# All embedding rows gathered once at the start into a DRAM scratch and reloaded per sequence, with part of the set-up moved behind the first sequence's work

## Chip, cores and metric

One core of a Trainium2 chip. The metric is the device time of one launch in microseconds, for 64 sequences of 256 tokens; the output is a [16384, 128] matrix in f32.

## What is computed

The reference passes token ids through three stages, all at width 128:

1. **Tower.** `emb[ids] + pos`, then two reversible layers of hashed attention and a feed-forward part. Only the parts that survive in the kernel matter here: a first FFN (LayerNorm, 128 to 512, GELU, back to 128), then a LayerNorm, queries and keys in 8 heads with 4 hash rounds, bucket numbers by the largest rotation, a stable sort of the 256 tokens into 4 chunks of 64, softmax attention over a token's chunk and the one before, the output projection, and a second FFN.
2. **Linear attention.** Four projections with a batch norm folded in and a ReLU, keys times values per head, 0.125 as scale.
3. **Product-key experts.** Per token and head, the best 8 of 128 sub-keys in each of two halves, the best 8 of their sums, hence 64 expert numbers per token in a table of 16384 rows. For each expert: `gelu(z . down_row) * gate`, times the `up_row`, summed over the 64.

```
x = emb[ids] + pos                      # (64, 256, 128)
h = tower(x);  h2 = h + linear_attention(h)
q = z @ Wq.T + bq                       # 8 heads, two halves of 64
idx, score = top8(q1 @ K1.T  (+)  q2 @ K2.T)
out = h2 + sum_k softmax(score)_k * gelu(z . w_down[idx_k]) * w_up[idx_k]
```

## The kernel before

**Tiling.** A sequence is two tiles of 128 tokens, tokens on the partitions. The experts of a sequence are 128 gathers (2 tiles x 64 experts), in 8 groups of 16. One gather is one indirect DMA issued by GpSimd (POOL): 128 table rows of 1 KB (a down row and an up row), one per token, into one slot of the `ring`. The ring holds 4 groups: group g writes place g % 4 and has to wait until TensorE has used what was there (`slots_free`, signalled by `experts(g - 4)`).

**Order of the work.** The order on every engine is written out by hand and held together by semaphores. Each pass of the loop works on two sequences at a time, or three: `head(it)` and `tail(it)` do the expert groups of sequence `it` and weave in the attention, the second FFN, the linear attention and the choice of experts of `it + 1` (in `head`), and the embedding, first FFN, projections and bucket numbers of `it + 2` (in `tail`).

- **POOL** (L388 to L395) issues the gathers of groups 0 to 2 of sequence `it`, then the two embedding gathers of sequence `it + 2` (`gather_embeddings`, L366, L370), then those of groups 3 to 7. The embedding gathers wait for `ids_ready`. The expert gathers of a tile wait for `index_ready[t]`, the signal of the copy at L1113. The last two sequences (62 and 63) have no embedding gathers.
- **VectorE (DVE)** writes `ids_now` for `it + 2` at the start of `head` (`ids_ahead`, L914), does the dot products `dots(g)` (L1140), each half group after a wait for its gathers, and the small work of the tower. In `head` it goes: `dots(4)`, second FFN, `dots(5)` up to row 9, `linear_attention` (L1048), the rest of `dots(5)`, `linear_attention_out` (L1052), `finish(0)` (L1152, which waits for the sum of groups 0 to 3 on TensorE), then the top-8 searches (L1064, L1069), `choose`, `mark`, `sum_numbers` (L1108), `hand_over_numbers(0)` (L1113: `x_index`, tile 0, of `it + 1`). `tail` starts with `embed(it + 2)` (L917), which waits for the embedding rows.
- **ScalarE (ACT)** moves transposed data out of PSUM, does GELU and exponentials, and scales the up rows (L751).
- **TensorE (PE)** does the projections and `experts(g)` (L596), the sum of a group's scaled rows. In `head`, `experts(3)` stands behind the linear attention of `it + 1`; in `tail`, `experts(6)` stands behind the first FFN and the projections of `it + 2`.
- **SP** issues the loads of the start and the store of each finished tile (L348).

**The start.** SP issues 11 loads with one semaphore and 8 small ones for the rotations (L339); POOL clears `rot_sb` and issues four weight loads (L360 to L363). VectorE waits for all 11 loads, wraps and clamps the token ids (L852 to L855), TensorE turns them so that a tile's ids stand on the partitions (L402), and VectorE copies them to `ids_col`. The two engines and ScalarE then fold the batch norm into the weights, the first layer's bias into `pos_sb` (L879), multiply `Wq` with the sub-keys into `key_x` (L424) and its bias into `key_bias` (L430, and three casts and two subtractions on VectorE, L889 to L892). Only after that is `ids_now` written and sequence 0 embedded. Set-up data lies in the ring, which is empty at that time.

Of the kernel before, what the change touches and what calls it, by code (L numbers as in the profile page):

```python
# [35 lines left out]
P = 128  # L36
# [63 lines left out]
def build(nc, ids, emb, pos, vecs, consts, b2, wqk, wv, wo, rots, w1, w2, wblk, wq, keysT, table, out):  # L100
    batches = ids.shape[0] // TILES
    vocabulary = emb.shape[0]
    with ExitStack() as ctx:
# [13 lines left out]
        ids_rows = sb("ids_rows", [P, P], I32)  # L117
        ids_col = sb("ids_col", [P, P], I32)
# [22 lines left out]
        ids_now = sb("ids_now", [P, TILES], I32)  # L141
# [70 lines left out]
        ids_f, ids_wrap, first_bias, first_value, w_v0, w_o0 = (ring[:, 0, n, 0, :] for n in range(6))  # L212
        wq_rows, key_rows = (ring[:, 3, 4 * n:4 * n + 4, :, :].rearrange("p a b d -> p (a b) d") for n in range(2))
        key_bias_f = ring[0:3, 3, 8:16, :, :].rearrange("p h c e -> p h c e")
        wblk_rows, wblk_scaled = (ring[:, n, 0:2, :, :].rearrange("p a b d -> p (a b) d") for n in (1, 2))

        masked_flat = masked_v[:, :, :, :, :].rearrange("p t h c v -> p (t h c v)")
        choice = masked_flat[:, 0:ROWS * CAND].rearrange("p (c n) -> p c n", c=CAND)
# [21 lines left out]
        loaded = sem("loaded")  # L240
        tensor_loaded = sem("tensor_loaded")
        zeroed = sem("zeroed")
        rots_loaded = sem("rots_loaded")
        ids_wrapped = sem("ids_wrapped")
        setup_scaled = sem("setup_scaled")
        setup_psum = sem("setup_psum")
        setup_read = sem("setup_read")
        setup_keys = sem("setup_keys")
# [3 lines left out]
        ids_ready = sig("ids_ready", 1)  # L252
        emb_here = sig("emb_here", 16 * TILES)
# [59 lines left out]
        LOADS = 0  # L313

        @block.sync
        def _(sp):
            nonlocal LOADS

            def load(to, of):
                nonlocal LOADS  # L320
                sp.dma_start(to, of).then_inc(loaded, 16)
                LOADS += 1

            load(ids_rows[0:ids.shape[0], :], ids)
            load(cst[:, :], consts)
            load(vec[:, :], vecs)
            load(pos_sb[:, :, :], pos[0, 0:SEQ, :].rearrange("(t p) d -> p t d", p=P))
            load(b2_row[:, :], b2.rearrange("(a l) d -> a (l d)", a=1))
            load(w_qkv[:, 0:P], wqk[1])
            load(w_qkv[:, P:2 * P], wv[1])  # L330
            load(w_v0[:, :], wv[0])
            load(w_o0[:, :], wo[0])
            load(w_o1[:, :], wo[1])
            load(wblk_rows[:, :, :], wblk.rearrange("w o i -> o w i"))
# [10 lines left out]
            def store(it):  # L345
                for t in range(TILES):
                    sp.wait_ge(out_ready.sem, out_ready.at(it, t + 1))
                    sp.dma_start(out[bass.ds(it * SEQ + t * P, P), :], out_rows[:, t, :]).then_inc(stored[t].sem, 16)  # L348

            with sp.Fori(0, batches - 1) as i:  # L350
                store(i)
            store(batches - 1)
# [4 lines left out]
        def _(pool):  # L357
            pool.memset(rot_sb[:, :, :], 0.0).then_inc(zeroed, 1)

            pool.dma_start(w1_sb[:, :, :, :], w1.rearrange("l d (c f) -> d l c f", f=P)).then_inc(tensor_loaded, 16)  # L360
            pool.dma_start(w2_sb[:, :, :, :], w2.rearrange("l (c f) d -> f l c d", f=P)).then_inc(tensor_loaded, 16)
            pool.dma_start(wq_rows, wq.rearrange("(h n) d -> n h d", h=HEADS)).then_inc(tensor_loaded, 16)
            pool.dma_start(key_rows, keysT.rearrange("f (h e) -> f h e", h=HEADS)).then_inc(tensor_loaded, 16)  # L363
            pool.sem_inc(slots_free.sem, RING)

            def gather_embeddings(it):  # L366
# [982 lines left out]
```

## Time and profile before

| | us |
|---|---|
| median of 3 runs | 10931.88 |
| lowest, highest | 10925.62, 10944.32 |
| span of the profiled execution (first to last instruction) | 10942.2 |
| POOL busy | 8067.1 (74%) |
| VectorE busy | 8329.3 (76%) |
| TensorE busy, mean granted clock | 6671.8 (61%), 0.745 |
| ScalarE busy | 3855.3 (35%) |
| DMA | 1098.56 MB, mean 100 GB/s |

The three times are those of whole launches. The profiled execution's own launch time is not listed apart; its span of 10942.2 us lies inside the three, 2.1 us below the highest. The span runs from the first to the last instruction. Busy shares are means over a start of some 200 us, which is mostly set-up and the first sequence's tower, and 64 sequences after it.

### The profile page before, as it was taken

What the parts mean: (1) busy time and instruction counts of PE and PEld (TensorE: products, weight loads), DVE (VectorE), ACT (ScalarE), POOL (GpSimd) and SP (SyncE); (2) the same over time, 40 slices, a digit from 0 to 9 for tenths busy, and PEclk for the clock granted to TensorE, in tenths of its full rate; (3) what the DMA queues carried; (4) which work ended last, traced back from release to release, by engine and by line L of the source; (5) the groups of instructions that cost most, each with busy time, mean ns of one, the idle gap of its engine ahead of it and who ended that gap; (6) DMA issues with size and microseconds to landing.
All of it is one profiled execution on the core that took longest, in us unless ns stands there. A gap on an engine that the chain in (4) does not pass through costs nothing.

```text
span 10942.2 us, 119040 instructions
## 1 busy us (share of the span) xinstructions
PE 6671.8 (61%) x20046; PEld 3859.1 (35%) x20046; DVE 8329.3 (76%) x41188; ACT 3855.3 (35%) x10954; POOL 8067.1 (74%) x8329
## 2 busy tenths in 40 slices
PE   4566666665666666666666666666666666666663
PEld 3333333333333333333333333333333333333331
DVE  6777787787777777877877778778777777787784
ACT  1333333333333333333333333333333333333332
POOL 2777777777777777777777777777777777777777
PEclk7777777777777777777777777777777777777776
DMA  1333333333333333333333333333333333333333
GB/s 39 102 103 102 103 101 102 103 101 102 102 102 102 102 102 103 101 102 103 102 102 103 102 103 101 102 103 101 102 102 102 102 102 102 103 102 102 102 102 98
DMA packets 419437, 1098.56 MB, mean 100 GB/s; under 512 B 136161, under 2 KB 154210, under 8 KB 418914
## 3 DMA queue, kind: packets, MB, share of 16 engines
q0 software_dynamic: 397888, 1084.76, 34.7%
q1 hardware_dynamic: 21026, 9.45, 0.3%
q14 instruction: 515, 4.22, 0.1%
q8 instruction: 8, 0.13, 0.0%
HBM read 1085.28 MB, written 8.39 MB: 100 GB/s over the span
## 4 chain that ended last, share of the span: by engine, by line
POOL 46%; DVE 22%; issue 18%; PE 9%; DMA 2%; DVEq 2%; ACT 1%; POOLq 0%; SPq 0%; ACTq 0%; PEldq 0%
POOL ring L383 45%; DVE half_i L1069 5%; DVE half_s L1064 3%; PE ps_mix L596 3%; DVE ring L1140 2%; DMA ring<-table,x_index 2%; DVE best_p L1095 1%; DVE expert L1108 1%; POOL emb_rows L370 1%; PE ps_wide L477 1%; DVE masked_v L1104 1%; DVEq L833 1%; PE ps_wide L444 1%; DVE best_s L1089 1%; PE ps_pair L571 1%
## 5 line engine op out<-in xcount | busy, mean ns | idle before, releaser
L383 POOL DMA_INDIRECT ring<-table,x_index x8192 | 7939.0, 969 | 2722.0 <-issue 2462.5
L596 PE MATMUL ps_mix<-ring,cst 128*128 128x512 f32 x4096 | 2425.4, 751 | 801.4 <-ACT ring L751 801.4
L1140 DVE SCALAR_TENSOR_TENSOR ring<-ring,x_expert 128x128 f32<-128x128 f32 x8192 | 1838.2, 287 | 1149.0 <-DMA ring<-table,x_index 1144.3
L751 ACT ACTIVATE ring<-ring,value 128x128 f32<-128x128 f32 x8192 | 2452.7, 388 | 559.2 <-DVE value L1147 559.2
L596 PEld LDWEIGHTS ps_mix<-ring,cst 128*128 128x128 f32 x4096 | 983.9, 249 | 2039.2 <-issue 1151.6
L438 PE MATMUL ps_tr<-cst,xhat 128*128 128x128 f32 x512 | 155.3, 400 | 1430.8 <-DVE xhat L905 1430.8
L518 PE MATMUL ps_wide<-masked_v,weights 128*128 128x272 f32 x4096 | 1006.3, 400 | 27.6 <-DVE picked L1012 23.6
L518 PEld LDWEIGHTS ps_wide<-masked_v,weights 128*128 128x128 f32 x4096 | 760.8, 191 | 288.3 <-DVE picked L1012 117.9
L1140 DVE DVE_READ_ACCUMULATOR ring<-ring,x_expert 128x1 f32 x8192 | 668.2, 82 | 0.0
L438 PEld LDWEIGHTS ps_tr<-cst,xhat 128*128 128x128 f32 x512 | 70.7, 186 | 1560.8 <-DVE xhat L905 1537.2
L1016 DVE TENSOR_REDUCE hashed<-picked 128x136 f32<-128x544 f32 x512 | 548.1, 1071 | 46.7
L746 ACT ACTIVATE gelu<-dot 128x16 f32<-128x16 f32 x512 | 107.8, 211 | 1281.8 <-DVE ring L1140 1281.1
L682 ACT ACTIVATE xT<-ps_tr,vec 128x256 f32<-128x256 f32 x192 | 108.2, 563 | 1246.3 <-PE ps_tr L438 1246.3
L1012 DVE TENSOR_TENSOR picked<-ps_wide,own 128x272 f32<-128x272 f32 x1024 | 400.4, 432 | 98.9 <-PE ps_wide L518 98.9
L571 PE MATMUL ps_pair<-bqT,kv_diag 128*128 128x256 f32 x128 | 77.6, 710 | 616.8 <-DVE kv_diag L1048 616.8
L716 ACT ACTIVATE weights<-ps_pair 128x512 f32<-128x512 f32 x512 | 284.3, 595 | 413.0 <-PE ps_pair L489 408.7
L444 PE MATMUL ps_wide<-xT,w_sb 128*128 128x256 f32 x1024 | 371.4, 525 | 83.9 <-ACT xT L682 83.9
L982 DVE SCALAR_TENSOR_TENSOR below<-ps_tr,probe 96x256 f32<-96x256 f32 x896 | 375.6, 419 | 59.1 <-PE ps_tr L496 0.8
L489 PE MATMUL ps_pair<-qT,kT 32*128 32x256 f32 x2048 | 376.7, 418 | 55.7 <-ACT weights L716 55.7
L680 ACT ACTIVATE xT<-ps_tr 128x256 f32<-128x256 f32 x128 | 49.0, 383 | 864.6 <-PE ps_tr L438 864.6
L587 PE MATMUL ps_pair<-key_x,xT 128*128 128x256 f32 x1024 | 351.1, 488 | 0.0
L587 PE MATMUL ps_wide<-key_x,xT 128*128 128x256 f32 x1024 | 334.6, 469 | 0.0
(208 smaller groups left out, 10719.8 us busy)
## 6 DMA issues: line engine op xcount, KB each, us to landing
ring<-table,x_index POOLq DMA_INDIRECT x8192, 2.9
out<-out_rows SPq DMA_DIRECT2D x128, 64.0 KB
emb_rows<-emb,ids_now POOLq DMA_INDIRECT x128, 3.4
w_sb<-w POOLq DMA_DIRECT2D x2, 512.0 KB, 6.2
ring<-wq POOLq DMA_DIRECT2D x1, 512.0 KB, 8.3
ring<-keysT POOLq DMA_DIRECT2D x1, 512.0 KB, 9.0
ring<-wblk SPq DMA_DIRECT2D x1, 256.0 KB
cst<-consts SPq DMA_DIRECT2D x1, 174.5 KB
```

Source lines behind the costliest of these rows:

```text
L383: pool.indirect_dma_start(out=ring[:, g % RING, s, :, :].rearrange("p a d -> p (a d)"), out_offset=None, in_=table, in_offset=bass.Indirec ...
L444: mm = pe.matmul(ps_wide[0][:, c * SEQ:(c + 1) * SEQ], w1_sb[:, layer, c, :], xT[:, :], start=True, stop=True)
L489: mm = pe.matmul(ps_pair[n % 2][:, t * SEQ:(t + 1) * SEQ], kT[rows, n // 4, t * P:(t + 1) * P], qT[rows, n // 4, :], start=True, stop=True)
L518: mm = pe.matmul(pv_bank(head, t)[:, 0:MASKED], weights[:, head, kt, t * P:(t + 1) * P], masked_v[:, kt, head, :, :].rearrange("p c v -> p ...
L587: mm = pe.matmul(halves_bank(n)[:, t * 2 * EXPERTS:(t + 1) * 2 * EXPERTS], xT[:, t * P:(t + 1) * P], key_x[:, n, :, :].rearrange("p c e -> ...
L596: mm = pe.matmul(ps_mix[:, :, :], ident, ring[:, g % RING, 4 * n:4 * n + 4, 1, :], start=(first and n == 0), stop=(g % (GROUPS // TILES) = ...
L751: ins = act.activation(ring[:, g % RING, s, 1, :], ring[:, g % RING, s, 1, :], ACT.Copy, scale=value[:, g % RING, s:s + 1])
L982: dve.scalar_tensor_tensor(below[:, :], keys, 0.5 / (1 << bit), probe[:, 0:1].to_broadcast([3 * ORDERS, SEQ]), ALU.mult, ALU.is_lt, accum_ ...
L1012: ins = dve.tensor_tensor(picked[:, head % 2, t, :, :], pv_bank(head, t)[:, 0:MASKED].rearrange("p (c v) -> p c v", v=VC), own[:, t, HASHE ...
L1016: dve.tensor_reduce(hashed[:, head, :, :, :].rearrange("p t r v -> p (t r) v"), picked[:, head % 2, :, :, :].rearrange("p t (r c) v -> p ( ...
L1069: ins = dve.max_index(half_i[:, t, n, half, :], half_s[:, t, n, half, :], view[:, t, half, :])
L1140: ins = dve.scalar_tensor_tensor(row, row, 1.0, x_expert[:, t, :], ALU.mult, ALU.mult, accum_out=dot[:, g % 2, s:s + 1])
```

## The change

The embedding rows of all 64 sequences are gathered at the start. The first two tiles go straight to `emb_rows`; the other 126 go to slots of the ring, 16 tiles to each half of a ring place. SP copies each half, once its gathers have landed, to a DRAM scratch `emb_all` [128, 128 tiles, 128]. POOL waits for all eight copies before its first expert gather. In the loop, SP loads the two tiles of sequence `it + 2` from the scratch into `emb_rows`, between the stores of tile 0 and tile 1 of sequence `it`; POOL's loop is 64 equal passes of 128 gathers. The ids arrive already turned (the host passes `x.reshape(128, 128).T`), so the turn on TensorE goes away, and `ids_now` and `ids_ahead` with it.

The start is put in another order. Loads have a semaphore per purpose; the four weight loads are issued by ScalarE instead of POOL. `setup_first` (the bias in `pos_sb`, `b2`) comes before `embed(0)`. `setup_block` (batch norm, transposed weights) comes behind sequence 0's first FFN on TensorE, and `setup_keys` (`key_x` and the bias products) behind its queries and keys. The bias products are read by ScalarE behind the first two heads' exponentials, and split into bf16 parts by VectorE behind `half_sums(0)`. Set-up data lies in `masked_v` and `rot_abs` instead of the ring.

```diff
-        ids_now = sb("ids_now", [P, TILES], I32)
+        slot_tiles = GROUP * 2
+        emb_slots = [ring[:, n, :, :, :].rearrange("p a b d -> p (a b) d") for n in range(RING)]
+        emb_all = nc.dram_tensor("emb_all", (P, TILES * batches, P), F32, kind="Internal").ap()
...
+        halves_kept = [(n, max(n * GROUP, TILES), min((n + 1) * GROUP, TILES * batches))
+                       for n in range(2 * RING) if n * GROUP < TILES * batches]
...
         @block.sync
-            load(ids_rows[0:ids.shape[0], :], ids)
-            load(cst[:, :], consts)
...
+            sp.dma_start(ids_rows[:, :], ids).then_inc(ids_loaded, 16)
+            sp.dma_start(vec[:, :], vecs).then_inc(first_loaded, 16)
...
+            def keep_embeddings(n, first, last):
+                sp.wait_ge(emb_gathered[n], 16 * (last - first))
+                sp.dma_start(emb_all[:, first:last, :], emb_slots[n // 2][:, first - n // 2 * slot_tiles:last - n // 2 * slot_tiles, :]
+                             ).then_inc(emb_kept, 16)
+
+            def load_embeddings(it):
+                sp.wait_ge(y1_made.sem, y1_made.at(it - 1, 1))
+                sp.dma_start(emb_rows[:, :, :], emb_all[:, bass.ds(it * TILES, TILES), :]).then_inc(emb_here.sem, 16)
+
+            keep_embeddings(*halves_kept[0])
+            sp.wait_ge(emb_kept, 16)
+            load_embeddings(1)
+            for half in halves_kept[1:]:
+                keep_embeddings(*half)
+            sp.wait_ge(emb_kept, 16 * len(halves_kept))
+            with sp.Fori(0, batches - 2) as i:
+                store(i, 0)
+                load_embeddings(i + 2)
+                store(i, 1)
...
         @block.gpsimd
-            pool.dma_start(w1_sb[:, :, :, :], w1.rearrange("l d (c f) -> d l c f", f=P)).then_inc(tensor_loaded, 16)
...
+            pool.wait_ge(ids_ready, 1)
+            for t in range(TILES):
+                pool.indirect_dma_start(
+                    out=emb_rows[:, t, :], out_offset=None, in_=emb,
+                    in_offset=bass.IndirectOffsetOnAxis(ap=ids_col[:, t:t + 1], axis=0)).then_inc(emb_first, 16)
+            for n, first, last in halves_kept:
+                for tile in range(first, last):
+                    pool.indirect_dma_start(
+                        out=emb_slots[n // 2][:, tile % slot_tiles, :], out_offset=None, in_=emb,
+                        in_offset=bass.IndirectOffsetOnAxis(ap=ids_col[:, tile:tile + 1], axis=0)).then_inc(emb_gathered[n], 16)
...
-            gather_embeddings(0)
-            gather_embeddings(1)
-            with pool.Fori(0, batches - 2) as i:
-                gather_experts(i, range(0, 3))
-                gather_embeddings(i + 2)
-                gather_experts(i, range(3, GROUPS))
-            gather_experts(batches - 2, range(GROUPS))
-            gather_experts(batches - 1, range(GROUPS))
+            pool.wait_ge(emb_kept, 16 * len(halves_kept))
+            with pool.Fori(0, batches) as i:
+                gather_experts(i, range(GROUPS))
...
         @block.tensor
-            tail(-2, groups=False)
+            setup_first()
+            token_mix(0)
+            setup_block()
+            queries_keys(0)
+            setup_keys()
+            scores(0, range(0, EARLY_HEADS))
+            turn_sort_keys(0)
+            scores(0, range(EARLY_HEADS, HEADS))
...
         @block.vector
-            def ids_ahead(it):
-                dve.tensor_copy(ids_now[:, :], ids_col[:, bass.ds(it * TILES, TILES)]).then_inc(ids_ready.sem, 1)
...
-                if ids_left:
-                    ids_ahead(it + 2)
...
+            setup_first()
+            embed(0, emb_first)
+            setup_block()
+            first_ffn(0)
+            heads(0)
...
             half_sums(0)
+            setup_key_bias()
             second_ffn(0)
...
-        "ids": a["x"].reshape(sequences * TILES, P),
+        "ids": a["x"].reshape(sequences * TILES, P).T,
```

## Rows read from the trace of the kernel before

**Rows 1.** The page: span, chain by line.

```profile
span 10942.2 us, 119040 instructions
...
POOL ring L383 45%; DVE half_i L1069 5%; DVE half_s L1064 3%; PE ps_mix L596 3%; DVE ring L1140 2%; DMA ring<-table,x_index 2%; DVE best_p L1095 1%; DVE expert L1108 1%; POOL emb_rows L370 1%; PE ps_wide L477 1%; DVE masked_v L1104 1%; DVEq L833 1%; PE ps_wide L444 1%; DVE best_s L1089 1%; PE ps_pair L571 1%
```

**Rows 2.** Waits of POOL, whole span: total us, times, longest.

```profile
POOL ring L383 <- issue: 2462.5, 8084, 0.3
POOL ring L383 <- DVE x_index L1113: 246.1, 64, 96.7
```

**Rows 3.** Groups of instructions on POOL: busy us, mean ns, idle before.

```profile
L370 POOL DMA_INDIRECT emb_rows<-emb,ids_now x128 | 123.8, 967 | 133.8 <-DVE ids_now L915 95.4 <-issue 38.4
```

**Rows 4.** Timeline of POOL, one sequence: start us, us, instruction, idle before.

```profile
5186.47 0.95 POOL L383 DMA_INDIRECT ring<-table,x_index  x1 [0.30 <-issue]
...
5231.21 0.94 POOL L383 DMA_INDIRECT ring<-table,x_index  x1 [2.81 <-DVE x_index L1113]
```

**Rows 5.** Timeline of VectorE, the same sequence.

```profile
5179.16 0.29 DVE L1140 SCALAR_TENSOR_TENSOR ring<-ring,x_expert 128x128 f32<-128x128 f32 x1 [4.53 <-DMA ring<-table,x_index]
...
5189.24 0.29 DVE L1140 SCALAR_TENSOR_TENSOR ring<-ring,x_expert 128x128 f32<-128x128 f32 x1 [8.27 <-DMA ring<-table,x_index]
...
5198.57 0.69 DVE L1152 TENSOR_REDUCE mix<-ps_mix 128x128 f32<-128x512 f32 x1 [1.68 <-PEq L602]
...
5230.02 0.20 DVE L1113 CAST x_index<-expert 128x64 int32<-128x64 f32 x1
```

**Rows 6.** Timeline of POOL: first gathers of sequences 0 and 61.

```profile
201.44 0.94 POOL L383 DMA_INDIRECT ring<-table,x_index  x1 [96.65 <-DVE x_index L1113]
...
10427.86 0.94 POOL L383 DMA_INDIRECT ring<-table,x_index  x1 [1.57 <-DVE x_index L1113]
```

**Rows 7.** Timelines, `experts(3)` in two sequences; a window (last three: clock, DMA, GB/s).

```profile
5192.72 5.72 PE L596 MATMUL ps_mix<-ring,cst 128*128 128x512 f32 x8
...
5183.30:5197.00 13.70, 6.52 (x12) 3.22 (x13) 5.12 (x32) 0.38 (x1) 10.35 (x12) 0.50 0.35 105
...
7035.60 4.18 PE L596 MATMUL ps_mix<-ring,cst 128*128 128x512 f32 x8
...
7072.58 0.95 POOL L383 DMA_INDIRECT ring<-table,x_index  x1 [1.56 <-DVE x_index L1113]
```

**Rows 8.** DMA issues: median us from issue to landing.

```profile
emb_rows<-emb,ids_now POOLq DMA_INDIRECT x128, 3.4
w_sb<-w POOLq DMA_DIRECT2D x2, 512.0 KB, 6.2
...
ring<-keysT POOLq DMA_DIRECT2D x1, 512.0 KB, 9.0
```

**Rows 9.** Timelines of SP and VectorE, the start.

```profile
0.76 0.38 SPq L321 DMA_DIRECT2D ids_rows<-ids  x1
...
14.41 0.23 DVE L852 CAST ring<-ids_rows 128x128 f32<-128x128 int32 x1 [14.41 <-DMA ring<-wblk]
...
55.66 0.43 DVE L919 TENSOR_TENSOR y<-emb_rows,pos_sb 128x256 f32<-128x256 f32 x1 [5.51 <-DMA emb_rows<-emb,ids_now]
...
153.48 0.42 DVE L1043 SCALAR_TENSOR_TENSOR h<-ps_wide,half_sum 128x256 f32<-128x256 f32 x1 [6.30 <-PE ps_wide L451]
```

**Rows 10.** Groups of instructions, first 300 us: the key set-up.

```profile
L424 PE MATMUL ps_pair<-ring 64*128 64x128 f32 x32 | 6.2, 437 | 1.3 <-ACT key_x L674 0.7 <-DVEq L833 0.6
L430 PE MATMUL ps_wide<-ring,bq 64*3 64x128 f32 x32 | 6.1, 411 | 0.0
L890 DVE SCALAR_TENSOR_TENSOR ring<-key_bias,cst,ring 3x2048 f32<-3x2048 bf16 x2 | 4.7, 2340 | 0.2
L889 DVE CAST key_bias<-ring 3x2048 bf16<-3x2048 f32 x2 | 2.4, 1216 | 0.2
```

**Rows 11.** Timelines of TensorE and POOL: `experts(6)`, then group 2's first gather.

```profile
5260.72 3.60 PE L596 MATMUL ps_mix<-ring,cst 128*128 128x512 f32 x8
...
5272.61 0.98 POOL L383 DMA_INDIRECT ring<-table,x_index  x1 [0.30 <-issue]
```

More of the change, by code:

```diff
@@ L100, in build @@
 def build(nc, ids, emb, pos, vecs, consts, b2, wqk, wv, wo, rots, w1, w2, wblk, wq, keysT, table, out):
-    batches = ids.shape[0] // TILES
+    batches = ids.shape[1] // TILES
     vocabulary = emb.shape[0]
@@ L343, in _, with store @@
                 sp.sem_inc(stored[t].sem, 1)
-            def store(it):
-                for t in range(TILES):
[L347 to L352, printed above, removed]
+            def store(it, t):
+                sp.wait_ge(out_ready.sem, out_ready.at(it, t + 1))
+                sp.dma_start(out[bass.ds(it * SEQ + t * P, P), :], out_rows[:, t, :]).then_inc(stored[t].sem, 16)
+            def keep_embeddings(n, first, last):
[15 more added lines that the diff above has]
+                store(i, 1)
+            for it in range(batches - 2, batches):
+                for t in range(TILES):
+                    store(it, t)
             for t in range(TILES):
@@ L407, in _ @@
-            for n in range(4):
-                last = pe.transpose(ps_pair[0][:, n * P:(n + 1) * P], wblk_scaled[:, n, :], ident)
-            last.then_inc(setup_psum, 1)
-            for n in range(3):
-                last = pe.transpose(ps_pair[1][0:1, n * P:(n + 1) * P], bn_bias[:, n + 1:n + 2], ident)
-            last.then_inc(setup_psum, 1)
-            pe.wait_ge(setup_read, 1)
-            pe.matmul(ps_wide[0][:, 512:512 + P], first_value[:, :], w_o0[:, :], start=True, stop=True).then_inc(setup_psum, 1)
@@ new lines, in setup_block @@
+            def setup_block():
+                pe.wait_ge(wblk_ready, 1)
+                for n in range(4):
+                    last = pe.transpose(ps_pair[0][:, n * P:(n + 1) * P], wblk_scaled[:, n, :], ident)
+                last.then_inc(wblk_in_psum, 1)
+                for n in range(3):
+                    last = pe.transpose(ps_pair[1][0:1, n * P:(n + 1) * P], bn_bias[:, n + 1:n + 2], ident)
+                last.then_inc(wblk_in_psum, 1)
+                pe.wait_ge(late_loaded, 16 * 4)
+                pe.wait_ge(rots_loaded, 16 * HEADS)
+                pe.wait_ge(wblk_read, 2)
@@ new lines, in setup_keys @@
+            def setup_keys():
+                pe.wait_ge(keys_loaded, 2 * 16)
+                pe.wait_ge(kT_ready.sem, kT_ready.at(0, 1))
+                for four in range(2):
+                    for half in range(2):
+                        if four:
+                            pe.wait_ge(key_x_ready, half + 1)
+                        rows = slice(64 * half, 64 * half + 64)
+                        for n in range(4):
+                            mm = pe.matmul(ps_pair[half][:, n * EXPERTS:(n + 1) * EXPERTS], wq_rows[rows, 4 * four + n, :],
+                                           key_rows[rows, 4 * four + n, :], start=True, stop=True)
+                        mm.then_inc(key_x_in_psum, 1)
+                pe.wait_ge(abs_taken.sem, abs_taken.at(0, TILES))
@@ L421, in _ @@
                 for half in range(2):
                     rows = slice(64 * half, 64 * half + 64)
[L423 to L432 removed]
+                    for n in range(HEADS):
+                        mm = pe.matmul(ps_wide[half][0:3, n * EXPERTS:(n + 1) * EXPERTS], bq3[rows, n, :], key_rows[rows, n, :],
+                                       start=True, stop=True)
@@ new lines, in setup_key_bias @@
+            def setup_key_bias():
+                dve.wait_ge(key_bias_read, 2)
+                for part in range(2):
+                    step(dve.tensor_copy(key_bias[:, :, :, :], key_bias_f))
+                    step(dve.scalar_tensor_tensor(key_bias_f, key_bias[:, :, :, :], cst[0:3, C_PART + part:C_PART + part + 1], key_bias_f,
+                                                  ALU.mult, ALU.add))
+                dve.tensor_copy(key_bias[:, :, :, :], key_bias_f).then_inc(key_bias_ready, 1)
```

255 lines of the change are left out of this document (129 added, 126 removed).

## The prediction

> **What bounds the kernel now.** I read the page first. GpSimd (POOL) and VectorE (DVE) are each busy for some three quarters of a span of 10942.2 us; neither looks full, but 45% of the chain that ended last is the expert gather at L383 [rows 1]. The waits of POOL say what the other quarter is: 2462.5 us in 8084 pauses of 0.3 us for "issue", that is, between one gather and the next, and 246.1 us in 64 waits for `x_index`, of which one is 96.7 us [rows 2]. So a gather costs POOL its 0.97 us and 0.30 us more, and outside the first wait the engine is idle for another reason only (246.1 - 96.7) / 63 = 2.37 us per sequence. An embedding gather has the same price: mean 967 ns, with 38.4 us over 126 pauses [rows 3], so 1.27 us each and 2.53 us a pair.
>
> POOL still waits once a sequence, so I looked at what closes the loop. In the timeline of one sequence POOL starts the next one's gathers 1.0 us after VectorE has written `x_index` (5230.02 + 0.20 to 5231.21, 2.81 us idle) [rows 4, 5]. VectorE in turn waits for gathers: 4.53 us for the first half of group 5 and 8.27 us for its second half, whose last gather ended at 5187.42; VectorE goes on at 5189.24 and needs 41.0 us to the next `x_index` [rows 4, 5]. Nothing in these 41 us waits for a later gather. The period is therefore a ring: 1.0 us, the gathers of groups 0 to 5 with the embedding pair between groups 2 and 3 (98 in all), 1.8 us until the last has landed, 41 us of VectorE. The 98 gathers are the POOL part, and VectorE arrives 8 us early at its meeting point. A period is (10427.86 - 201.44) / 61 = 167.65 us [rows 6].
>
> Inside the 41 us stands one wait that varies. VectorE waits 1.68 us for the mix of group 3 at 5198.57 [rows 5]; TensorE, which sat idle while VectorE waited for the gathers, runs these 8 matmul records in 5.72 us, most of them at a granted clock of 0.50 (1.2 GHz), which lasts to 5197.0, and in another sequence in 4.18 us [rows 7]. The first ended with 2.81 us of POOL idleness, the second with 1.56 us [rows 4, 7]. The mean wait of 2.37 us says that about two thirds are of the first kind.
>
> **The change, part by part.**
>
> **The loop loses the pair.** All 62 passes that gathered embeddings lose two gathers from the POOL part of the ring. Nothing takes their place on POOL, and the three waits and counts around them go too (inside the 0.30 us). 62 x 2.53 = 157.1 us. So 167.65 becomes 165.1 us. VectorE has the slack to follow: its waits for group 5 (4.53 + 8.27 us) stay as they are, since both ends move together, and what shrinks is its wait for group 4 ahead of them [rows 5].
>
> **VectorE loses the copy of two ids** at the start of each pass: 0.2 us and no gain, as it waits later anyway.
>
> **The reload.** SP issues one 128 KB load a sequence between its two stores, behind the wait for `out_ready` of tile 0. In the sequence read, that is after 5198.57 + 1.3 = 5199.9 [rows 5]; the rows are wanted right behind `x_index`, at 5230.2. It has 30 us. The nearest rows are 3.4 us for a 64 KB embedding gather and 9.0 us for 512 KB [rows 8]; I take 5 us, hidden, cost nothing. SP's first wait (`y1_made` of the sequence before) is long past, and the store of tile 1 behind the load comes some 80 us later. Were the cover gone, `embed` would be late and with it the tower's projections and experts(6) on TensorE.
>
> **The start: POOL.** The ids are the first load (issued 0.76 us [rows 9]). They land after 3.4 us at the least (the embedding gather [rows 8]) and 13.7 us at the most (VectorE waited until 14.41 us for all eleven loads [rows 9]). I take 3.4, since the queue is empty in front of it: 4.2 us. Five small VectorE operations of 0.23 us with a drain each make 1.6 us, POOL's start 0.9 us: first gather at 6.7 us. Then 128 at 1.27 us, 162.6 us: the last is issued at 168.0 and lands at 171.4. SP then issues the last half's copy, 1 MB from the ring to DRAM. No row shows a store of that size: from 6.2 us (a 512 KB load) to 18 us (twice the 9.0 of the slowest [rows 8]). I take 9.0: 180.8 us, and POOL starts at 181.7. The seven earlier copies have 20 us each and do not queue. All copies are done by SP; while it waits there it holds back only the first store, which comes more than 130 us after the first expert gather. With the least of each, POOL starts at 179; with the most, at 201.
>
> On that copy the Trainium skill (DMA: Bandwidth & Descriptors, Anatomy of one DMA) fits 2.0 us plus the bytes over 436 GB/s, which is 4.4 us for 1 MB; with it the sum would come out 4.6 us lower. That fit is for transfers issued by GpSimd alone, and the loads of rows 8, many in flight together, took longer, so the sum stays with the rows.
>
> **The start: the tower of sequence 0.** `embed` ran at 55.66 and `x_index` came at 201.44 - 1.0 [rows 6, 9], 144.8 us. Now `embed` waits for six loads, two short matmuls and the first gathers, issued by 8.0 and landed by 11.4; at least 11.4, at most 18, I take 14.5. That alone puts `x_index` at 159. The key set-up that ran ahead of `embed` now runs behind the first FFN: on TensorE 6.2 + 6.1 us, on VectorE two operations of 2.34 us and three casts of 1.2 us, 8.3 us [rows 10]. The VectorE part stands where it waited 6.30 us for the second FFN [rows 9]: 2 us exposed. Of TensorE's 12.3 us most falls beside VectorE's bucket work: between 0 and 12.3 exposed, I take 3. `x_index` at 164, at most 180. POOL's own 181.7 ends last, and the part of the change that moves key set-up is hidden behind the gathers whatever it costs up to some 17 us. The weight loads that POOL issued go to ScalarE, idle then: nothing.
>
> So the first expert gather starts at 181.7 instead of 201.44: 19.7 us.
>
> **The sum.** 157.1 + 19.7 = 176.8 us off the profiled execution, 10942.2 to 10765.4 us of span. The end behind the last gather is not touched. The span stands 10.3 us above the median of the three runs (10931.88; they reach from 10925.62 to 10944.32, so 2.1 us above the span at most). Taken off the median, 10755.1 us. The runs scatter by 0.17%, so 0.2% (22 us) is what can be told from no change.
>
> **The rivals.**
>
> **Start not gained.** If ids or copies take their upper ends, POOL starts at 201 and only the loop counts: 10775 us. Against it: the queue is empty for the ids. 8%.
>
> **Another granted clock.** The 1.3 us of the group 3 mix depend on where TensorE's clock comes back up. At a period 2.5 us shorter it may come back early in nearly all sequences (40 of 62 change: 50 us less, 10705) or late in nearly all (22 change: 28 us more, 10783). For it: a fixed period can lock. Against it: both kinds alternate in stretches now. 5%, both together.
>
> **VectorE and TensorE set the period, not POOL.** Then the two gathers turn into POOL's wait for `x_index` (2.4 to 4.9 us) and only the start is gained, 10912 us: no change that can be measured. Against it stand VectorE's waits on DMA of 4.53 and 8.27 us; these would have to be zero. 3%.
>
> **Slower: the reload lands late.** `embed` has 30 us, and behind it TensorE's experts(6), which ended at 5264.32 and frees the slot for the gather at 5272.61, another 8.3 us [rows 11]. From 38 us to landing on, each us is one of the period; from 41 us on the kernel is slower than before. At 45 us it would be 62 x 4.5 - 20 = 259 us slower, 11190. It needs the SP queue or DRAM to be some five times slower than the 9.0 us row. 2%.
>
> **The change doesn't do what it says** can be set aside nearly: L370 is no longer in any loop.
>
> **How the numbers follow.** The forecast has 82%. Its own bounds: start 179 to 201 (-3, +19), clock term -15 to +15 around its present mix, scatter of the runs -6 to +12. Together 10728 to 10791. The range takes in the first rival and the late half of the second, and leaves out 3 + 2% and the early lock. Faster by over 0.2%: 95%; within: 3%; slower: 2%.
>
> **What would show it.** POOL: 128 gathers of embeddings up to about 169 us, first expert gather near 182, waiting for the copies and not for `x_index`; its wait for `x_index` still 1.6 or 2.8 us a sequence, and a period of 165.1 us. VectorE: its waits in front of group 5 still near 4.5 and 8.3 us, no wait at `embed`. Wrong would be: a POOL wait for `x_index` of 4 us or more (then VectorE closes the loop), a VectorE wait on `emb_rows`, a POOL wait for slots.

## The result, and the profile after

| | before | after | predicted |
|---|---|---|---|
| median, us | 10933.24 (4 runs, 10925.62 to 10944.32) | 10809.47 (4 runs, 10808.66 to 10818.83) | 10755 |
| span of the profiled execution, us | 10942.2 | 10817.0 | 10765.4 |

The ratio is 0.9887, with a 95% interval of 0.9874 to 0.9899. The change is faster by 124 us, or 1.1%, where 177 us were forecast, and the time lies 18 us above the range of 10728 to 10791. The page of the kernel after, its first line and its chain by line:

```profile
span 10817.0 us, 119189 instructions
...
POOL ring L410 52%; DVE half_i L1129 5%; DVE half_s L1124 3%; PE ps_mix L627 2%; DMA ring<-table,x_index 2%; DVE best_p L1155 1%; DVE expert L1168 1%; DVE ring L1200 1%; POOL ring L397 1%; DVE masked_v L1164 1%; DVE best_s L1149 1%; PE ps_pair L602 1%; PE ps_pair L605 1%; PE ps_wide L618 1%; PE ps_wide L508 1%
```

The chain looks as before [rows 1], with more of it on the expert gathers. POOL's waits, in the columns of [rows 2]:

```profile
POOL ring L410 <- issue: 2492.1, 8105, 22.7
POOL ring L410 <- DVE x_index L1173: 140.3, 63, 2.8
...
POOL ring L410 <- PE ps_mix L627: 7.3, 24, 0.3
```

POOL waits 140.3 / 63 = 2.23 us a sequence for `x_index`, where it was 2.37. The wait of 96.7 us is gone, and 22.7 us stands in its place, under "issue". No new wait has come. Now where POOL is at the start and at sequence 61, and the copy that it waits for on SP:

```profile
4.61 1.09 POOL L392 DMA_INDIRECT emb_rows<-emb,ids_col  x1 [2.91 <-DVE ids_col L915]
...
170.50 0.95 POOL L397 DMA_INDIRECT ring<-emb,ids_col  x1 [0.30 <-issue]
194.19 0.95 POOL L410 DMA_INDIRECT ring<-table,x_index  x1 [22.75 <-issue]
...
10307.27 0.94 POOL L410 DMA_INDIRECT ring<-table,x_index  x1 [2.80 <-DVE x_index L1173]
```

```profile
189.19 0.33 SPq L361 DMA_DIRECT2D emb_all<-ring  x1
```

VectorE hands over the first `x_index` long before POOL can use it:

```profile
162.70 0.20 DVE L1173 CAST x_index<-expert 128x64 int32<-128x64 f32 x1
```

Against [rows 6] the profiled 125.2 us split into three. The first expert gather comes 201.44 - 194.19 = 7.3 us earlier (forecast 19.7). From there to sequence 61 it takes 10113.1 us instead of 10226.4, 113.3 us less (forecast 61 x 2.53 = 154.3); the period is 165.79 us, not 165.1. From there to the end it takes 4.6 us less. So two terms are short, the start by 12.5 us and the loop by 41.

**The start: what is late.** The last embedding gather is issued at 170.50, near the forecast (168), though by two misses that cancel in part: the first came at 4.61 instead of 6.7, and the 127 steps to the last took 165.9 us instead of 161.3. The last copy is issued only at 189.19, 17.7 us after that gather has left POOL. The DMA issues of the page (median us from issue to landing):

```profile
emb_rows<-emb_all SPq DMA_DIRECT2D x63, 128.0 KB, 2.6
emb_all<-ring SPq DMA_DIRECT2D x7, 1024.0 KB, 20.6
ring<-emb,ids_col POOLq DMA_INDIRECT x126, 13.1
```

```profile
DMA to landing us min/median/max: 6.5/13.1/19.2
```

The second fence is the summary of L397 by source line; that of L361, the copies, is

```profile
DMA to landing us min/median/max: 3.9/19.3/22.6
```

An embedding gather lands after 13.1 us, at the worst 19.2, where two at a time took 3.4 [rows 8]. Windows (us, then each engine's busy time, granted clock, DMA share, GB/s):

```profile
24.00:28.00 4.00, 1.62 (x15) 1.27 (x13) 2.37 (x13) 0.96 (x2) 3.09 (x4) 1.00 0.90 51
60.00:160.00 100.00, 55.71 (x182) 39.13 (x182) 74.80 (x292) 10.41 (x20) 76.85 (x77) 0.67 0.91 90
200.00:220.00 20.00, 0.00 (x0) 0.00 (x0) 5.97 (x36) 1.02 (x1) 15.12 (x17) 0.50 0.37 102
```

The DMA engines are busy for 0.90 of the time and move 51 GB/s; in the loop they move twice that with a share of 0.37. So it is the single reads that are slow, not the amount of data that is large.

**The loop: what got slower.** VectorE's waits for the two halves of group 5 (in brackets; [rows 5] has those of before) are what they were, 4.5 and 8.3 us:

```profile
5281.29 0.29 DVE L1200 SCALAR_TENSOR_TENSOR ring<-ring,x_expert 128x128 f32<-128x128 f32 x1 [4.66 <-DMA ring<-table,x_index]
...
5291.34 0.29 DVE L1200 SCALAR_TENSOR_TENSOR ring<-ring,x_expert 128x128 f32<-128x128 f32 x1 [8.26 <-DMA ring<-table,x_index]
```

So the gathers still close the loop. I split each period of the trace at the points of the forecast's ring; the numbers are means over 60 sequences. From the start of the first gather to the start of the last of group 5 it took 123.60 us before and takes 121.90 after, 1.70 less; the pair's 2.53 us should all have gone. From that last start until VectorE goes on (2.76) and from `x_index` to POOL's first gather (1.0) nothing changed; VectorE's part fell by 0.18. What takes longer is single gathers. An undisturbed gather takes 0.945 us. What a sequence's first 96 gathers take above that, summed, I call the stretch: 2.33 us before and 3.16 after, 0.83 us more, and 2.53 - 0.83 = 1.70. The stretched gathers overlap a few VectorE operations. Two such places, VectorE first, POOL second:

```profile
5173.06 0.82 DVE L1162 TENSOR_TENSOR masked_v<-best_bf,cand 128x1280 bf16<-128x1280 bf16 x1
5173.95 1.49 DVE L1164 TENSOR_TENSOR masked_v<-masked_v,pair_i 128x1280 f32<-128x1280 bf16 x1
...
5255.59 1.23 DVE L1082 TENSOR_TENSOR picked<-hashed,inv_sum 128x1024 f32<-128x1024 f32 x1
```

```profile
5173.19 1.50 POOL L410 DMA_INDIRECT ring<-table,x_index  x1 [0.30 <-issue]
5175.00 1.26 POOL L410 DMA_INDIRECT ring<-table,x_index  x1 [0.30 <-issue]
...
5255.79 1.84 POOL L410 DMA_INDIRECT ring<-table,x_index  x1 [0.30 <-issue]
```

Each gather begins inside a product and ends 0.82 us after it: 5256.82 and 5257.63, 5175.44 and 5176.26, 5173.88 and 5174.69. The edge is sharp. Over the whole trace after, all 427 gathers that began between 0.045 us behind the start and 0.14 us ahead of the end of one of the five large products with both inputs in SBUF (L1022, L1062, L1082, L1162, L1164) ended 0.81 to 0.83 us after it; all 187 that began between 0.06 us ahead of its start and 0.04 us behind it took 0.95 us. So a shift of VectorE by a few hundredths of a microsecond can make a gather over 1 us longer. Inside the reductions L1021, L1076 and L1168, which have one input and last 1.07 to 2.32 us, 692 gathers began, and none took more than 0.96 us. The short dot products (L1200) hold many gathers a little, 0.60 us a sequence in all.

The largest change is at L1082 (L1022 before): 0.37 gathers a sequence were held there before, 1.00 after, for 0.30 and 0.75 us a sequence. The later gathers now meet VectorE at another phase, the time between a gather's start and a VectorE operation's.

### The profile page after: what moved, and what is told of

Same layout as the page of the kernel before. It is cut to its first block, busy times and chain, and to the rows that moved or that the text cites. A ratio compares the mean times of both kernels' runs of the same rounds, so it can differ in the third digit from the quotient of the medians.

```text
span 10817.0 us, 119189 instructions
## 1 busy us (share of the span) xinstructions
PE 6655.2 (62%) x20045; PEld 3835.0 (35%) x20045; DVE 8313.6 (77%) x41122; ACT 3857.7 (36%) x10956; POOL 8117.7 (75%) x8325
## 4 chain that ended last, share of the span: by engine, by line
POOL 53%; issue 19%; DVE 18%; PE 7%; DMA 2%; DVEq 1%; ACT 0%; POOLq 0%; ACTq 0%; PEldq 0%
POOL ring L410 52%; DVE half_i L1129 5%; DVE half_s L1124 3%; PE ps_mix L627 2%; DMA ring<-table,x_index 2%; DVE best_p L1155 1%; DVE expert L1168 1%; DVE ring L1200 1%; POOL ring L397 1%; DVE masked_v L1164 1%; DVE best_s L1149 1%; PE ps_pair L602 1%; PE ps_pair L605 1%; PE ps_wide L618 1%; PE ps_wide L508 1%
## 5 line engine op out<-in xcount | busy, mean ns | idle before, releaser
L1200 DVE SCALAR_TENSOR_TENSOR ring<-ring,x_expert 128x128 f32<-128x128 f32 x8192 | 1837.2, 285 | 1066.6 <-DMA ring<-table,x_index 1061.8
L1200 DVE DVE_READ_ACCUMULATOR ring<-ring,x_expert 128x1 f32 x8192 | 653.9, 80 | 0.0
L1076 DVE TENSOR_REDUCE hashed<-picked 128x136 f32<-128x544 f32 x512 | 548.3, 1071 | 46.7
L1062 DVE TENSOR_TENSOR masked_v<-v_one,seen 128x1088 f32<-128x1088 f32 x256 | 319.3, 1307 | 4.8
## 6 DMA issues: line engine op xcount, KB each, us to landing
emb_all<-ring SPq DMA_DIRECT2D x7, 1024.0 KB, 20.6
ring<-emb,ids_col POOLq DMA_INDIRECT x126, 13.1
```

The costliest lines, as they stand in the source:

```text
L1076: dve.tensor_reduce(hashed[:, head, :, :, :].rearrange("p t r v -> p (t r) v"), picked[:, head % 2, :, :, :].rearrange("p t (r c) v -> p ( ...
L1200: ins = dve.scalar_tensor_tensor(row, row, 1.0, x_expert[:, t, :], ALU.mult, ALU.mult, accum_out=dot[:, g % 2, s:s + 1])
```

## The experiments

**Theory A (start):** 12247 of the input's 16384 ids are 7999 or more, and L914 clamps them to the table's last row, 7999, so three quarters of all descriptors read one 512-byte row; these reads queue. Rival: 128 gathers in a row, or copies beside them, are slow whatever they read. **Theory B (loop):** a gather that begins while VectorE runs an operation with two operands in SBUF is held until that operation ends, and finishes 0.82 us later. Rivals: the reload on SP; a busy VectorE slows gathers whatever its operands. The first eight kernels ran beside kernels before of 10946.57 us (e1, e3, e4, e5) and 10933.26 us (e2, e6, e7, e8), the last four of 10935.10 us. Differences between kernels of different groups, after (beside 10933.24) among them, are uncertain by these 13 us; where it matters the period of the profile stands beside them.

**e1: other rows.**

```diff
-                step(dve.tensor_scalar(ids_f, ids_f, 0.0, float(vocabulary - 1), ALU.max, ALU.min))
+                step(dve.tensor_scalar(ids_f, ids_f, 0.25, float(vocabulary - 1), ALU.mult, ALU.min))
```

> The changed kernel, but a token id is multiplied by 0.25 where it was cut off at 7999, so other embedding rows are read: three quarters of the ids were over the end of the table and all read its last row. Theory A (the embedding gathers of the start queue up because most of their descriptors read one and the same DRAM row): the gathers land some 3 to 4 us after their issue instead of 13.1 us (median), the DMA share of the first 170 us falls from 0.92 to under 0.6, the last copy to the scratch is issued near 175 us instead of 189.2, the first expert gather starts near 180 us instead of 194.2, and the time falls by 12 to 15 us. Rival (512-byte rows and the copies together fill the DMA engines, whatever is read): landing stays near 13 us, the first expert gather at 194, the time within 3 us.

Profile of this kernel: the L397 summary, a DMA issue, and the first expert gather.

```profile
DMA to landing us min/median/max: 2.4/2.5/4.5
...
emb_all<-ring SPq DMA_DIRECT2D x7, 1024.0 KB, 4.1
...
176.96 0.94 POOL L410 DMA_INDIRECT ring<-table,x_index  x1 [6.55 <-issue]
```

As many gathers, as many bytes, other rows: landing 13.1 to 2.5 us, copies 20.6 to 4.1, first expert gather 194.2 to 177.0. The window of 24 to 28 us:

```profile
24.00:28.00 4.00, 2.29 (x18) 1.95 (x17) 1.91 (x11) 0.95 (x2) 3.08 (x4) 1.00 0.47 174
```

Half the DMA share moves 3.4 times the bytes. That shows for the profile that the rows read are the cause; in what way one row is slow to read is not shown. The time did not follow: 10828.75 us (ratio 0.9892, 0.9876 to 0.9909), although the profiled execution took 10789.13 and three timed ones 10827.76 to 10835.94. On the time this run is inconclusive; e10 repeats the question.

**e2: no reload in the loop** (sequences from 2 on use the rows of sequence 1, so the output leaves theirs out).

```diff
-                load_embeddings(i + 2)
...
-                    dve.wait_ge(emb_here.sem, emb_here.at(it, 0))
+                    dve.wait_ge(emb_here.sem, 16)
```

> The changed kernel without the reloads of the loop: from sequence 2 on the embedding rows of sequence 1 are used again, so the 62 loads of 128 KB from the scratch and VectorE's wait for them are left out. Theory B (port collisions with VectorE set the missing 0.7 us a sequence): the period stays at 165.8 within 0.2 us and the time within 12 us. Rival C (the reload takes DMA time from the expert gathers or delays a store): the period falls to about 165.1 us, the time by 35 to 45 us.

10802.56 us (0.9879, 0.9864 to 0.9895), 7 us under after, period 165.63, 3.05 us stretch. The reload costs at most some 0.16 us a sequence: it is hidden, as forecast.

**e3: one factor of L1082 in PSUM.** The reciprocals `inv_sum` lie in free columns of `ps_tr`.

```diff
-        inv_sum = sb("inv_sum", [P, TILES * ORDERS])
+        inv_sum = ps_tr[:, SEQ:SEQ + TILES * ORDERS]
```

> The changed kernel, with the reciprocals of the attention sums written to free columns of a PSUM bank, so that the following product (VectorE, 1.22 us, line 1082 of the changed kernel) has one operand in SBUF and one in PSUM instead of two in SBUF. Nothing else moves. Theory B (an expert gather of POOL that meets a VectorE operation with two SBUF operands is stretched until that operation ends, and in the changed kernel this product catches a gather in 8 of 10 sequences, before in 3 of 10): the gathers beside the product go back to 0.95 us, the stretch of gathers in groups 0 to 5 falls by about 0.6 us a sequence, the period from 165.8 to about 165.2 and the time by 30 to 45 us. Rival (the longer gathers come from the reload or from the scratch traffic, and only coincide with the product): no change beyond 5 us.

10772.14 us (0.9837, 0.9821 to 0.9854): 37 us below after. Only this operand was changed; the stretch fell to 2.41 us and the period to 165.13, the forecast's 165.1.

**e4: VectorE later.** An idle fill of `picked` ahead of the thresholds, to move VectorE against the gathers.

```diff
+                    dve.memset(picked[:, 0, :, :, :], 0.0)
```

> The changed kernel with one idle fill of a dead buffer (0.5 us of VectorE, no SBUF input) at the start of each pass, where VectorE has more than 10 us of slack before it waits for group 5. Theory B: the fill costs nothing itself, but VectorE's later operations now fall on other moments of the gathers' 1.25 us rhythm; the stretch changes, so the period moves by 0.2 to 0.9 us (12 to 55 us in all), in the direction of more if the product at line 1082 then begins in the middle of a gather. Rival (the gathers' length has nothing to do with where VectorE's operations fall): within 5 us.

10838.46 us (0.9897, 0.988 to 0.9913): 29 us above after, though VectorE has slack. By the ratios to their own kernels before (0.9897 and 0.9887) it would be 11 us, so the profile's period is the better figure. Its period is 166.12 and its stretch 3.44 us; most of what came lies beside the two-operand product L1062 (0.23 to 0.76 us). The period's 0.33 us are 20 us over the run: a fill of half a microsecond in VectorE's slack moves the time.

**e5: three products.** e3, and `rot_max` (L1022) and a copy of tile 1's pair numbers (L1164) in PSUM too, the latter for one more copy on VectorE.

```diff
+        inv_sum = ps_tr[:, SEQ:SEQ + TILES * ORDERS]
+        rot_max = ps_tr[:, SEQ + 64:SEQ + 64 + ORDERS]
...
+                if t == 1:
+                    numbers = ps_pair[0][:, 0:HEADS * CAND].rearrange("p (n c) -> p n c", c=CAND)
+                    dve.tensor_copy(numbers, pair_i[:, n, :])
```

> As the kernel with the reciprocals in PSUM, and in the same way the maxima of the bucket search and, by a small copy, the expert numbers of tile 1, which the 1.49 us product of the choice reads. Theory B: these two stretch gathers of groups 0 and 1 by 0.9 and 0.2 us a sequence, all of it inside the ring that sets the period; with the first that makes 1.6 us a sequence, a period of 164.1 us and about 100 us less than the changed kernel. Rival: no change beyond 5 us, or a loss of 10 to 20 us for the extra copy.

10693.41 us (10692.83 to 10694.06; 0.9767, 0.9751 to 0.9783): 116 us below after. Period 163.86 (1.93 us less, 120 us over 62 sequences), stretch 1.32 us. VectorE and POOL beside the changed product:

```profile
5113.76 1.49 DVE L1168 TENSOR_TENSOR masked_v<-masked_v,ps_pair 128x1280 f32<-128x1280 bf16 x1
```

```profile
5114.02 0.95 POOL L410 DMA_INDIRECT ring<-table,x_index  x1 [0.30 <-issue]
```

A gather 0.26 us into the same 1.49 us of work is no longer held.

**e6: the same three on the kernel before,** to see what the change is worth without held gathers.

> The kernel before with the same three operands in PSUM (the reciprocals, the bucket maxima, the expert numbers of tile 1). Theory B: its groups 0 to 5 lose the stretch of 0.3 + 0.9 + 0.1 us a sequence; the period falls from 167.6 to about 166.3 us, the time by 80 us, to 10850. With the collisions gone on both sides, the changed kernel in its PSUM form is faster than this one by 62 x 2.5 + 7 = 162 us, closer to the predicted 177 than the measured 124 was. Rival: no change against the kernel before.

10864.88 us (10858.07 to 10892.11; 0.9935, 0.992 to 0.995). Against e5 the change is worth 10864.88 - 10693.41 = 171.5 us; as it stood, 124. The start gives 8.5 of it in the profiles (first expert gather at 198.78 and 190.23), so some 163 us are the loop's, near the 157.1 that the forecast computed. The profile of e6 is of its slowest run: there the period is 166.93, 3.07 us above e5's, of which the pair is 2.53 and VectorE's own part 0.46 us; why that part differs is not shown. The stretch is about equal in both, 1.38 and 1.32 us.

**e8: the kernel before without the pair in the loop** (its embeddings from 2 on are left out).

```diff
-                gather_embeddings(i + 2)
```

> The kernel before, with nothing but the 62 pairs of embedding gathers of its loop left out (the rows of sequence 1 are used again). It keeps its start and its copy of the ids on VectorE. By the ring alone: 62 x 2.53 = 157 us faster than before, near 10776. Theory B: the gathers of groups 3 to 5 now meet VectorE's operations at other moments, so it is off that number by 10 to 50 us, as the changed kernel is. Rival C: it is right on 157 us, since it has no reload.

10787.42 us (0.9863, 0.9848 to 0.9878): 146 us for the pair alone, period 165.28, 2.37 us less. This part by itself comes near the forecast's 157, and again stretched gathers take the rest (2.64 us, 0.3 more than before). So the larger loss in the kernel after does not come from taking out the pair alone: beside the product of the attention mean (L1082 after) 0.53 gathers a sequence are held in e8, 1.00 in after. The length of the start doesn't set it either: e5, e9 and e10 reach the first expert gather at 190.23, 172.15 and 178.43 us, and their periods are 163.86, 163.82 and 163.83. What does is not shown. One difference in the traces is a pause of VectorE of 0.38 us a pass ahead of L1047, put down to no other engine, which neither the kernel before nor e8 has.

**e7: ring places apart.** e5, with POOL waiting per ring place for its two copies, the waits inside the loop.

```diff
+                    if g < RING:
+                        pool.wait_ge(emb_kept[g], 32)
...
-            pool.wait_ge(emb_kept, 16 * len(halves_kept))
```

> The changed kernel with the three operands in PSUM and, besides, POOL waiting for the scratch copies slot by slot: group 0 of the first sequence for the two halves that lay in ring place 0, group 3 for those in place 3. The last copies are due 60 us later then, and the first expert gather starts at once behind the last embedding gather, near 173 us instead of 194. By theory A and B together: 21 us less than the form with three operands in PSUM, near 10690. Rival: the first expert gathers queue behind the embedding gathers that have not landed, and VectorE waits for them; then half of it or less, as the loop's ring only starts with the landing of group 5.

10681.78 us (0.9771, 0.9758 to 0.9784): 11.6 us below e5, although the first expert gather came at 171.93, 18.3 us earlier than in e5. The period rose to 164.03: with four more waits a pass, a gather is held 0.55 us in every sequence beside the product at L1169, whose factors both lie in SBUF.

**e9: the per-place waits in a first pass outside the loop.**

```diff
-            pool.wait_ge(emb_kept, 16 * len(halves_kept))
-            with pool.Fori(0, batches) as i:
-                gather_experts(i, range(GROUPS))
+            gather_experts(0, range(GROUPS), kept=True)
+            with pool.Fori(0, batches - 1) as i:
+                gather_experts(i + 1, range(GROUPS))
```

> This is e5_three_in_psum with POOL's one wait for all eight copies split: in a first pass outside the loop, group g of sequence 0 waits for the two copies of its own ring place only. The loop is that of e5. If e7 lost part of its start gain because its added waits in the loop moved the phase of the ring, this run keeps the first expert gather at 172 and the period of e5 (163.86): some 18 us less than e5, 10675 (10668 to 10682). If the 18 us of the start are given back for another reason (the store queue, the first sequence's own chain of VectorE), the time stays at 10682 or above.

10672.99 us (10671.25 to 10674.2; 0.9761, 0.9748 to 0.9774), first expert gather at 172.15, period 163.82: the whole start gain of 18 us is there once the loop is left alone. This is the fastest version with the reference's work: 2.4% below before, 1.3% below the change as made.

**e10: e5 with e1's other rows.**

> e5_three_in_psum with other embedding rows: the ids are multiplied by 0.25 before the limit of 7999, so nearly all name different rows (the output is that of other rows). e1 showed a first expert gather at 177 in its profile and a time that did not fall. Theory: the start is 13 us shorter and the loop the same, so e5 less 13, 10680 (10674 to 10687), first expert gather near 177. Rival: what the start gains is given back or e1's time had another cause (other data in the tower), then the time is that of e5 or above, 10693 to 10715, and the period above 163.86.

10680.21 us (10679.64 to 10681.0; 0.9768, 0.9753 to 0.9783), first expert gather at 178.43, period 163.83: 13 us below e5, as theory A says, in the time too. So e1's missing gain is not in the start. With the three products back in SBUF, e1's runs lay 47 us apart, here 1.4 us; that the phase of the loop settled otherwise in its slower runs fits, but they have no profile, and it is not shown.

**e11 and e12: idle products in VectorE's slack.** The kernel after, with eight products of 512 elements where VectorE waits 8.3 us for the second half of group 5. e11 has both factors in SBUF, e12 one in PSUM.

```diff
-                dots(5, it, range(0, 10))
+                dots(5, it, range(0, 8))
+                if tower:
+                    for n in range(8):
+                        step(dve.tensor_tensor(picked[:, :, :, :, :].rearrange("p a t c v -> p (a t c v)")[:, 0:512],
+                                          hashed[:, :, :, :, :].rearrange("p h t r v -> p (h t r v)")[:, 0:512],
+                                          hashed[:, :, :, :, :].rearrange("p h t r v -> p (h t r v)")[:, 512:1024], ALU.mult))
+                dots(5, it, range(8, 10))
```

In e12 the last factor is `ps_pair[0][:, :]`.

> The kernel after with work that nobody uses: in each sequence with a tower VectorE multiplies 512 by 512 elements eight times, both factors in SBUF, where it would otherwise stand idle 8.3 us for the second half of group 5's gathers. Theory B (a gather that begins while a VectorE operation with two SBUF operands runs is held until that ends): four gathers fall beside the fill, each held for 0.3 to 0.8 us, so the period grows by 1 to 3 us, 60 to 190 us in all: 10870 to 11000. Rival (VectorE's slack is free, only its own path counts): the time stays within 12 us of the kernel after, 10798 to 10822.

> The same eight idle multiplications at the same place, the second factor read from PSUM instead of SBUF. Theory B: no gather is held, the time stays within 12 us of the kernel after (10798 to 10822), and gathers beside the fill take 0.95 us. Rival (any busy VectorE slows a gather, whatever its operands): the same loss as in e11_fill_two_sbuf.

e11 took 10909.65 us (0.9977, 0.9968 to 0.9987), e12 10887.55 (0.9959, 0.9944 to 0.9974). Gathers beside the fill, e11 first:

```profile
5161.31 1.21 POOL L410 DMA_INDIRECT ring<-table,x_index  x1 [0.30 <-issue]
5162.82 1.22 POOL L410 DMA_INDIRECT ring<-table,x_index  x1 [0.30 <-issue]
5164.35 1.23 POOL L410 DMA_INDIRECT ring<-table,x_index  x1 [0.30 <-issue]
```

```profile
5150.47 0.95 POOL L410 DMA_INDIRECT ring<-table,x_index  x1 [0.30 <-issue]
5151.72 0.95 POOL L410 DMA_INDIRECT ring<-table,x_index  x1 [0.30 <-issue]
5152.97 0.94 POOL L410 DMA_INDIRECT ring<-table,x_index  x1 [0.30 <-issue]
```

The products last 0.69 us in both (count, then busy us and mean ns; e11 first):

```profile
L1257 DVE TENSOR_TENSOR picked<-hashed 128x512 f32<-128x512 f32 x504 | 348.7, 692 | 32.7
L1257 DVE TENSOR_TENSOR picked<-hashed,ps_pair 128x512 f32<-128x512 f32 x504 | 346.4, 687 | 32.9
```

Three gathers a sequence are held 0.28 us in e11, none in e12: B holds for what the operand does, and a VectorE that is merely busy holds no gather. The time of e11 lies in the range expected of it. That of e12 does not: it is 78 us above after, not within 12. The held gathers beside the fill come to 0.85 us a sequence, or 53 us, yet the two kernels lie only 22 us apart (periods 167.22 and 166.85), as e12 loses more elsewhere. So the larger part of the loss is common to both. VectorE stands idle 0.43 us at L901 in e12 and in e11 (0.07 in after), which the profile puts down to no other engine, and everything up to L1164 comes 0.33 us later against the gathers:

```profile
6368.61 0.16 DVE L901 TENSOR_TENSOR root_tmp<-variance,rstd 128x2 f32<-128x2 f32 x1 [0.43 <-issue]
...
6374.69 1.49 DVE L1164 TENSOR_TENSOR masked_v<-masked_v,pair_i 128x1280 f32<-128x1280 bf16 x1
```

```profile
6374.78 2.22 POOL L410 DMA_INDIRECT ring<-table,x_index  x1 [0.30 <-issue]
```

One gather now begins 0.09 us into the product and is held for all of it, 1.28 us over, in e11 as well, where after had 0.56 at L1162 and 0.32 at L1164. The stretch in e12 is 3.72 us against 3.16, the landing part 3.05 against 2.76, VectorE's part 40.39 against 40.12: 1.1 us a sequence in all. Why VectorE pauses at L901, and why the last gathers land 0.3 us later, stays open.

## Why the prediction was right or wrong

**The ring: right.** POOL's gathers, the landing and VectorE's 41 us still make the period, with the slack of 4.5 and 8.3 us unchanged. Of the rivals only the first came true, and in part: 12.5 of the start's 19.7 us were not gained, by the gathers' landing, which it did not name. The range held that alone; it did not hold it together with 41 us in the loop. Nor is the range the sum of its own bounds: -3 - 15 - 6 and +19 + 15 + 12 give 10731 to 10801. The measured time lies outside either.

**"62 x 2.53": mis-sized.** The step priced the removed instructions and took all others as fixed. The loop became 1.86 us a sequence shorter, not 2.53: -2.53 for the pair, +0.83 for gathers held by VectorE, -0.18 in VectorE's part. Those held gathers were in the trace before too, 2.33 us a sequence, and what they cost depends on where they fall; the range had no term for it. That held gathers are the cause is shown by e3 (one operand, the stretch back from 3.16 to 2.41 us, the period at the forecast's 165.1) and by e5 against e6 (with the holds beside the three changed products gone on both sides, some 163 us for the loop). Why the change moved the phase towards more of them stays open. The Trainium skill (SBUF — State Buffer, Who interferes with whom) says that a VectorE instruction with two SBUF inputs contends with a GpSimd instruction that reads SBUF. A gather reads its row numbers (`x_index`) from SBUF, and the traces agree: 1.2 us in e11 against 0.95 in e12. By that rule a plain subtraction was not safe.

**"128 at 1.27 us ... lands at 171.4": wrong.** POOL's side was near (last issue 170.5 against 168.0, two misses that cancel in part); the landing of 3.4 us came from two gathers at a time [rows 8] and was 13.1, up to 19.2, with 126 in a row. The bounds let the ids and the copy vary, and left this one fixed. It was the data: with other rows it is 2.5 us (e1), though the same rows, two gathers at a time, took 3.4. The clamp stands among the small VectorE operations that the forecast counted, and the step priced it without asking which rows it leaves to be read.

**"I take 9.0" for the copy: too high.** Issued at 189.19, it let POOL go on at 194.19: 5.0 us, of which POOL's start is 0.9. The summary of L361 has 3.9 us as the least, and e1's seven took 4.1. The estimate by the fit of the Trainium skill (DMA: Bandwidth & Descriptors, Anatomy of one DMA), 4.4 us, agrees with these rows, which are of copies that SP issued. The 9.0 hid part of the other miss: with 4.1 the sum gives 176.8, where e1, without the slow reads, measured 177.0, and after 194.2.

**"The seven earlier copies have 20 us each and do not queue": only just.** They took 20.6 us at the median, behind the slow reads, the longest 22.6, so some were still under way when the next was issued.

**The tower of sequence 0: right.** `x_index` came at 162.9 (forecast 164), and stood 31 us ahead of POOL's 194.19: the moved key set-up is hidden.

**Reload and clock: right.** The reload lands after 2.6 us (forecast 5), and e2, without it, is 7 us faster. POOL's mean wait for `x_index` went from 2.37 to 2.23 us, so the two kinds of sequences kept nearly their shares (mean granted clock 0.745 before, 0.747 after).

## What to carry to other kernels

Where one engine's short instructions close a loop, look for those that last longer than their median and for what they overlap: removing work shifts them all, and the saving can be given back at a product that has nothing to do with it. Here moving one factor of three products to PSUM was worth almost as much as the change (116 us against 124), and with these products out of the way on both sides the loop's gain came out near what was computed. Before a gather is priced, ask which rows it reads; here indices clamped to one row made gathers of the same size, 126 in a row, five times slower to land. Work put into an engine's slack is not free either, as it can move the phase of what comes behind it.

## What the runs showed of the hardware that was not expected

- A gather that began inside a VectorE product with two SBUF factors ended 0.82 us after it, at 0.69, 0.82, 1.23 and 1.49 us of product alike. One that began within 0.04 us of the product's start took 0.95 us, and so did one inside a product with a factor in PSUM.
- In a row of 126 gathers of 128 rows of 512 bytes, most of them the same row, the median landing was after 13.1 us (51 GB/s at a DMA share of 0.90); spread over the table, after 2.5 us (share 0.47 and 174 GB/s in the same 4 us).
- A 1 MB copy from SBUF to DRAM by SP took 4.1 us when nothing was in its way.
